# Attention scores issued in two skewed strip groups, row maxima in two bf16 pieces, and key products ahead of scores in one strip

### What is the reference?

```python
# L0
scores = jnp.einsum('bhqd,bhkd->bhqk', qh, kh) * scale
attn = jax.nn.softmax(scores, axis=-1)
out = jnp.einsum('bhqk,bhkd->bhqd', attn, vh)
...
# a1 and a2
a = jax.nn.softmax(jnp.einsum('bhsd,bhtd->bhst', q, k) * D ** (-0.5), axis=-1)
if causal:
    a = a * mask
o = jnp.einsum('bhst,bhtd->bhsd', a, v)
```

### What does the change do?

The scores of a unit are made in two groups at different times: strips 0 and 1 (the pair) one unit further ahead than strips 2 and 3 (the rest). VectorE reduces the pair of unit n+1 after the rest of unit n. The maxima are split into two bf16 pieces instead of three, so that one subtraction is left of two, and they have two buffers in turn. In a1 and a2 scores and key products are issued in one interleaved sequence in which strip 2 makes its key products first and its scores second; the transposed maxima go to bank 7 there, bank 6 in L0 as before.

```diff
@@ constants and buffers @@
-MAX_PARTS, MAX_WORDS = 4, 256
+MAX_PARTS, MAX_BUF, MAX_WORDS = 2, 136, 272
-        MX = max_rows[:, 0:4 * 32].rearrange("p (j w) -> p j w", j=4)
+        MX = [max_rows[:, MAX_BUF * k:MAX_BUF * k + 4 * 32].rearrange("p (j w) -> p j w", j=4) for k in range(2)]
-        def max_bank():
-            return key_bank(2).bitcast(BF16)
+        def max_bank(n):
+            return key_bank(2 if UNIT_OF[n][0] == "L0" else 3).bitcast(BF16)
@@ VectorE @@
-                def maxima(n):
-                    pp = 1 if nkeys(n) == P else 2
-                    width = 2 * MAX_PARTS // pp
-                    rows = MX[:, :, 0:2 * 2 * MAX_PARTS].rearrange("p j (s w) -> p j s w", w=width)
-                    high = MX_HIGH[:, 0:4 * 32].rearrange("p (j w) -> p j w", j=4)[:, :, 0:2 * 2 * MAX_PARTS].rearrange("p j (s w) -> p j s w", w=width)
-                    if n in (FIRST["a1"] + 2, FIRST["a2"] + 2):
-                        dve.wait_ge(sem["maxT_done"], n)
-                    for j, count in ((2, 2), (0, 2)) if UNIT_OF[n][0] == "L0" else ((3, 1), (2, 1), (0, 2)):
-                        dve.wait_ge(sem["s_done"], 4 * n + (1 if j == 3 else 4))
-                        src = ps[:, j:j + count, :]
-                        src = src.rearrange("p j (s k) -> p j s k", s=2) if pp == 1 else \
-                            src[:, :, 0:4 * KV].rearrange("p j (s k) -> p j s k", s=4)
-                        ins_ = dve.tensor_reduce(rows[:, j:j + count, :, 0], src, AX.X, ALU.max, negate=True)
-                        if j == (2 if UNIT_OF[n][0] == "L0" else 3):
-                            ins_.then_inc(sem["half_max"], 1)
-                        elif j == 2:
-                            ins_.then_inc(sem["value_max"], 1)
-                    step(ins_)
-                    step(dve.tensor_tensor(rows[:, :, :, 1], rows[:, :, :, 0], high[:, :, :, 0], ALU.subtract))
-                    if n == TOTAL_AT + 1:
+                def piece_width(n):
+                    return 2 * MAX_PARTS if nkeys(n) == P else MAX_PARTS
+                def raw_maxima(n):
+                    return MX[n % 2][:, :, 0:2 * 2 * MAX_PARTS].rearrange("p j (s w) -> p j s w", w=piece_width(n))
+                def reduced(n, j, count):
+                    src = ps[:, j:j + count, :]
+                    src = src.rearrange("p j (s k) -> p j s k", s=2) if nkeys(n) == P else \
+                        src[:, :, 0:4 * KV].rearrange("p j (s k) -> p j s k", s=4)
+                    return dve.tensor_reduce(raw_maxima(n)[:, j:j + count, :, 0], src, AX.X, ALU.max, negate=True)
+                def pair_maxima(n):
+                    dve.wait_ge(sem["pair_done"], 2 * n + 2)
+                    if n == TOTAL_AT + 2:
                         dve.tensor_scalar(mean_w[:], weight_sums(), 1.0 / (INNER * D), EPS, ALU.mult, ALU.max)
-                    dve.tensor_tensor(rows[:, :, :, 2], rows[:, :, :, 1], high[:, :, :, 1], ALU.subtract).then_inc(sem["max_ready"], 1)
+                    reduced(n, 0, 2).then_inc(sem["pair_max"], 1)
+                    if n == TOTAL_AT + 2:
+                        dve.wait_ge(sem["pair_max"], n + 1)
+                        dve.reciprocal(scale_w[:], mean_w[:]).then_inc(sem["scale_ready"], 1)
+                def rest_maxima(n):
+                    if UNIT_OF[n][0] == "L0":
+                        dve.wait_ge(sem["rest_done"], 2 * n + 2)
+                        reduced(n, 2, 2).then_inc(sem["half_max"], 1)
+                        dve.wait_ge(sem["half_max"], n + 1)
+                    else:
+                        dve.wait_ge(sem["rest_done"], 2 * n + 1)
+                        reduced(n, 3, 1).then_inc(sem["half_max"], 1)
+                        dve.wait_ge(sem["rest_done"], 2 * n + 2)
+                        reduced(n, 2, 1).then_inc(sem["value_max"], 1)
+                        dve.wait_ge(sem["value_max"], n - L0_UNITS + 1)
+                    rows = raw_maxima(n)
+                    pieces = MX_HIGH[:, MAX_BUF * (n % 2):MAX_BUF * (n % 2) + 4 * 32].rearrange("p (j w) -> p j w", j=4)[:, :, 0:2 * 2 * MAX_PARTS].rearrange(
+                        "p j (s w) -> p j s w", w=piece_width(n))
+                    dve.tensor_tensor(pieces[:, :, :, 1], rows[:, :, :, 0], pieces[:, :, :, 0], ALU.subtract).then_inc(sem["max_ready"], 1)
...
+                    pair_maxima(FIRST[a])
                     for i in range(count + (3 if a == "L0" else 2)):
                         if i < count:
-                            maxima(FIRST[a] + i)
-                        if FIRST[a] + i == TOTAL_AT + 1:
-                            dve.wait_ge(sem["max_ready"], TOTAL_AT + 2)
-                            dve.reciprocal(scale_w[:], mean_w[:]).then_inc(sem["scale_ready"], 1)
+                            rest_maxima(FIRST[a] + i)
+                        if i + 1 < count:
+                            pair_maxima(FIRST[a] + i + 1)
@@ TensorE @@
-                            ins_.then_inc(sem["s_done"], 1)
-                def scores(n):
-                    a = UNIT_OF[n][0]
-                    if a != "L0":
-                        if n >= FIRST[a] + 3:
-                            pe.wait_ge(sem["sums_read"], n - 2)
-                        scores_of(n, (3, 0, 1), 0)
-                        if n >= FIRST[a] + 3:
-                            pe.wait_ge(sem["os_ready"], n - 2 - L0_UNITS)
-                        scores_of(n, (2,), 0)
-                        scores_of(n, (3, 0, 1, 2), 1)
+                            ins_.then_inc(sem["pair_done" if j < 2 else "rest_done"], 1)
+                def scores(pair, rest):
+                    if pair is not None:
+                        pe.wait_ge(sem["pair_max"], pair)
+                    if pair == TOTAL_AT + 2:
+                        weights_total()
+                    if rest is None:
+                        scores_of(pair, (0, 1), 0)
+                        scores_of(pair, (0, 1), 1)
                         return
-                    scores_of(n, (0, 1), 0)
-                    if n >= FIRST[a] + 3:
-                        scores_of(n, (3,), 0)
-                        pe.wait_ge(sem["sums_read"], n - 2)
-                        scores_of(n, (2,), 0)
-                    else:
-                        scores_of(n, (2, 3), 0)
-                    scores_of(n, (0, 1, 3, 2), 1)
+                    if UNIT_OF[rest][0] != "L0":
+                        scores_of(rest, (3,), 0)
+                        scores_of(pair, (0, 1), 0)
+                        scores_of(rest, (2,), 0)
+                        scores_of(rest, (3,), 1)
+                        scores_of(pair, (0, 1), 1)
+                        scores_of(rest, (2,), 1)
+                        return
+                    if pair is not None:
+                        scores_of(pair, (0, 1), 0)
+                    scores_of(rest, (3,), 0)
+                    if rest >= FIRST["L0"] + 3:
+                        pe.wait_ge(sem["sums_read"], rest - 2)
+                    scores_of(rest, (2,), 0)
+                    if pair is not None:
+                        scores_of(pair, (0, 1), 1)
+                    scores_of(rest, (3, 2), 1)
...
-                        at = 2 * MAX_PARTS * t
-                        ins_ = pe.transpose(max_bank()[:, t * P:(t + 1) * P], MX_HIGH[:, at:at + P], identb[:])
+                        at = MAX_BUF * (n % 2) + 2 * MAX_PARTS * t
+                        ins_ = pe.transpose(max_bank(n)[:, t * P:(t + 1) * P], MX_HIGH[:, at:at + P], identb[:])
...
+                def scores_and_keys(pair, rest, n):
+                    a = UNIT_OF[n][0]
+                    if pair is not None:
+                        pe.wait_ge(sem["pair_max"], pair)
+                    if rest is not None and rest >= FIRST[a] + 3:
+                        pe.wait_ge(sem["sums_read"], rest - 2)
+                    for t in range(T):
+                        if rest is not None:
+                            scores_of(rest, (3,), t)
+                        if pair is not None:
+                            scores_of(pair, (0, 1), t)
+                        key_scores(n, (2,), t)
+                    if n > FIRST[a]:
+                        pe.wait_ge(sem["exp_done"], 2 * n)
+                    key_scores(n, (0, 1), 0)
+                    if rest is not None:
+                        if rest >= FIRST[a] + 3:
+                            pe.wait_ge(sem["os_ready"], rest - 2 - L0_UNITS)
+                        scores_of(rest, (2,), 0)
+                    pe.wait_ge(sem["maxT_ready"], n + 1)
+                    key_scores(n, (3,), 0)
+                    key_scores(n, (0, 1), 1)
+                    if rest is not None:
+                        scores_of(rest, (2,), 1)
+                    key_scores(n, (3,), 1)
                     shifts(n)
...
                         begun = n == n0 - 1 and a != "L0"
-                        third = n == n0 and a != "L0"
                         if n + 1 < n1 and not begun:
```

(35 more changed lines are left out.)

### What does the profiler show before the change?

How to read it: one execution, slowest core, us unless ns; L and a number is a source line. 1 busy time by engine, 2 the same in 40 slices (tenths; PEclk the granted TensorE clock), 3 DMA queues, 4 the chain that set the end, 5 groups by cost and what they waited for, 6 DMA issues and landing times.

```text
span 1043.2 us, 20705 instructions
## 1 busy us (share of the span) xinstructions
PE 987.8 (95%) x8447; PEld 710.8 (68%) x8455; DVE 520.2 (50%) x1294; ACT 438.4 (42%) x651; POOL 296.9 (28%) x470
## 2 busy tenths in 40 slices
PE   7888969999999999999999999999999999999997
PEld 5565636544467777757656656766766778999996
DVE  6688799966278898523253057883123234000000
ACT  5767568765455555441232245562122122122121
POOL 4035111111045555441230013775011011423211
PEclk9999989999999999999999999999999999999999
DMA  8500000000050100000000020006103146755500
GB/s 264 100 2 2 1 1 1 1 1 1 1 122 3 43 2 3 2 0 1 1 1 1 0 101 3 3 2 218 45 21 121 34 171 231 248 188 186 178 20 1
DMA packets 55359, 60.55 MB, mean 58 GB/s; under 512 B 23603, under 2 KB 47071, under 8 KB 55266
## 3 DMA queue, kind: packets, MB, share of 16 engines
q1 hardware_dynamic: 52322, 52.93, 16.2%
q0 software_dynamic: 2944, 6.30, 1.9%
HBM read 54.76 MB, written 7.21 MB: 59 GB/s over the span
## 4 chain that ended last, share of the span: by engine, by line
PE 79%; DVE 13%; ACT 3%; issue 2%; POOL 1%; DMA 1%; DVEq 0%; POOLq 0%; ACTq 0%
PE ps L2037 15%; PE ps L2358 11%; PE ps L2502 8%; PE ps L2515 8%; PE ps L1874 6%; PE ps L1914 4%; PE ps L1949 4%; PE ps L2436 3%; DVE max_rows L935 3%; PE ps L2171 2%; DVE small L1008 2%; PE ps L1871 2%; PE ps L1956 2%; PE ps L1812 2%; DVE small L825 2%
## 5 line engine op out<-in xcount | busy, mean ns | idle before, releaser
L935 DVE TENSOR_REDUCE max_rows<-ps 128x2 f32<-128x512 f32 (+2 forms) x176 | 149.7, 904 | 69.1 <-PE ps L1874 43.8
L2037 PE MATMUL ps<-r_w,r_k 128*128 128x256 f32 x512 | 113.2, 381 | 2.5 <-ACT r_k L1710 2.5
L2358 PE MATMUL ps<-r_a,r_w 128*128 128x512 f32 x256 | 112.0, 594 | 3.1 <-ACT r_a L1525 3.1
L2037 PEld LDWEIGHTS ps<-r_w,r_k 128*128 128x128 f32 x512 | 96.4, 190 | 18.6 <-issue 4.4
L1445 ACT ACTIVATE r_a<-ps 120x1024 f32<-120x1024 f32 (+1 forms) x80 | 77.5, 1021 | 64.9 <-PE ps L1922 64.9
L2358 PEld LDWEIGHTS ps<-r_a,r_w 128*128 128x128 f32 x256 | 48.2, 190 | 59.8 <-issue 56.0
L2502 PE MATMUL ps<-r_a,w_block 128*128 128x128 f32 x736 | 86.4, 275 | 1.0 <-ACT r_a L1774 1.0
L2502 PEld LDWEIGHTS ps<-r_a,w_block 128*128 128x128 f32 x736 | 85.6, 192 | 2.5 <-ACT r_a L1774 1.0
L1710 ACT ACTIVATE r_k<-ps,pvec 128x512 f32<-128x512 f32 x64 | 44.0, 687 | 101.0 <-PE ps L2358 101.0
L2515 PE MATMUL ps<-w_all,r_a 128*128 x368 | 83.2, 379 | 0.2 <-issue 0.2
L1782 ACT ACTIVATE r_a<-ps 128x512 f32<-128x512 f32 x46 | 27.5, 597 | 129.6 <-PE ps L2502 129.6
(11 more groups left out here) (276 smaller groups left out, 1771.7 us busy)
## 6 DMA issues: line engine op xcount, KB each, us to landing
w_block<-in_L_ffn_W SPq DMA_DIRECT2D x23, 1024.0 KB, 5.7
w_all<-in_L_ffn_W SPq DMA_DIRECT2D x8, 1024.0 KB, 9.6
r_w<-in_L_xattn_a_li_w SPq DMA_DIRECT2D x4, 1024.0 KB, 6.3
x_rows<-x_all SPq DMA_DIRECT2D x4, 512.0 KB, 3.0
x_rows<-r_a SPq DMA_DIRECT2D x4, 512.0 KB, 2.9
x_all<-in_x SPq DMA_DIRECT2D x3, 512.0 KB, 5.3
y_all<-in_L_ffn_w_gate SPq DMA_DIRECT2D x1, 1024.0 KB, 8.8
y_all<-in_L_ffn_w_up SPq DMA_DIRECT2D x1, 1024.0 KB, 11.2
```

What stands on the lines that cost most here:

```text
L935: ins_ = dve.tensor_reduce(rows[:, j:j + count, :, 0], src, AX.X, ALU.max, negate=True)
L2037: ins_ = pe.matmul(o[:, t // 2, (t % 2) * D:(t % 2 + 1) * D], src[:, c, t * P:(t + 1) * P], w[:, c, :], start=(c == 0), stop=(c == chunks ...
L2358: ins_ = pe.matmul(o, LI[a]["li2"][:, c, m * P:(m + 1) * P], FT3[:, c, :], start=(c == 0), stop=(c == KC - 1))
```

### How fast was the old version?

| | us |
|---|---|
| median of 3 runs | 1045.81 (1045.79 to 1046.24) |
| profiled execution: its time, its span | 1044.95, 1043.2 |
| PE, DVE, ACT, POOL busy in the span | 987.8, 520.2, 438.4, 296.9 |
| a1, 340 to 358 us: PE, DVE, ACT busy of 18.00 | 18.00, 14.92, 9.78 |
| a2, 650 to 668 us: PE, DVE, ACT busy of 18.00 | 18.00, 15.62, 9.68 |
| granted TensorE clock in both stretches | 1.00 |

### Faster or slower?

The kernel needs nearly the same time, 0.33% more.

The changed kernel takes 1048.58 us (median of 9 runs, 1047.94 to 1051.01), the kernel before 1045.81 us (9 runs beside them, 1044.4 to 1046.35). The ratio is 1.0033, with a 95% interval of 1.0025 to 1.0042: it is slower by a third of a per cent. The profiled execution took 1050.19 us with a span of 1048.3 us, so its trace holds about 1.6 us more than the median.

A forecast was written before the change was run, and what follows sets the result against it. The prediction took a loop between TensorE's scores and VectorE's reductions and read-out to bound the attentions. L0 -3, a1 -1.5 and a2 +1 sum to -3.5 us: 1042.3 us, between 1034 and 1048 us.

The forecast's parts named there:

- Step 1: Attentions: TensorE looks always busy, but its passes are tied to a loop through VectorE, 4.46 us per unit in L0.
- Step 2: L0: one subtraction, about 0.2 us with its gap, leaves the loop; 14 steady units give about 3 us.
- Step 3: a1: with strip 2's scores last, the loop takes about 4.5 us; 0.05 us less per unit, 1.5 us in a1.
- the named way to a slower kernel: a1 and a2: strip 2's last score 0.2 us later than reckoned; 46 units lose about 0.15 us each, about 1049 us.
- Step 4: a2: with more score records, a loss of about 1 us.

### Why was the prediction wrong?

The prediction said 3.5 us faster; the kernel became about 3 us slower (1048.58 against 1045.81 us), outside the range, which ended at 1048.

**The cause.** The change has three parts, and each was measured on top of the one before it, against the kernel before timed beside it. The maxima in two pieces alone saved 2.8 us (1042.52 against 1045.27). With the skewed strips and their two buffers on top (the changed kernel with its interleaving undone), the kernel took 1046.91 us at equal steady passes, so the skew cost 4.4 us (3.8 by the ratios, 1.0014 against 0.9978). This is the largest term, and the prediction had it at nothing. With the key products of a1 and a2 interleaved on top, the changed kernel took 2.8 us more than the kernel before instead of 1.6, so the interleaving cost 1.1 us by the medians and 2.0 by the ratios (1.0033 against 1.0014). With one wait moved and two products of one strip swapped with two of another, it saved 13.4 us (1033.51 against 1046.91).

The reason for this last part is a loop. As in the kernel before, TensorE waits for VectorE's read-out of the sums ahead of a pass's scores. New is that strip 2's two key products stand behind this wait as well, ahead of strip 2's scores. So one loop holds the read-out, four products of strip 2, its reduction, the subtraction, the pair's reduction and the next read-out. It takes 4.60 us in a1, where a pass of the kernel before took 4.545 us, and TensorE idles 0.50 us in each pass, 18.7 us in all (14.4 in a1, 4.3 in a2). With that wait moved behind strip 2's key products, which changed places with strip 3's scores, the kernel took 1033.51 us, 15 us less, and a pass of a1 4.27 us.

**Step 1, what bounds the attentions** (a loop through VectorE, while TensorE looks always busy). Right for L0, where the pass fell with VectorE's subtraction. Half right for a1: in the kernel before two limits were met at once. With 0.2 us taken from VectorE alone, a1 stayed at 4.545 us, so TensorE's chain held it. The forecast did name that chain and said that the interleaving shortens it. This was right (4.27 us a pass with TensorE busy throughout, once the wait was moved), but not for the reason given, that strip 2 ran alone for 0.86 us. In that time the kernel before issued key products of all four strips:

```profile
355.24 1.01 PE L1914 MATMUL ps<-r_q,r_k 32*128 32x256 f32 x12
```

In a pass of a1 of the changed kernel, 32 records of four strips were issued and ended within the 2.01 us up to the end of strip 2's last score, about what one strip's eight take in sequence (an estimate from the spacing of the records, 7 x 0.215 + 0.37 = 1.88 us). The Trainium skill's page "TensorEngine Tiling (Array Packing)", section "Key Properties", says that different tiles can load weights and multiply in parallel; the trace agrees.

**Step 2, L0 saves 0.2 us per unit, 3 us in all.** The saving itself was right: 4.27 us against 4.46 a unit, and 2.8 us in all where the two pieces were made alone. The sum did not arrive in the changed kernel, whose L0 ended 0.14 us later. Two of three reasons are the skew's, which was counted at nothing. The first read-out came 0.47 us later relative to the first reduction, since the skewed order begins with one more group. Two subtractions met a GpSimd operation and took 0.66 instead of 0.20 us, 0.9 us together. The third is that in this execution the granted clock was 0.66 from 85 to 90 us, where a pass took 6.30 us; in the kernel before the same pass took 5.35 us, and in the two other kernels with the skew, at a granted clock of 1.00, 5.08 us.

**Step 3, a1 saves 0.05 us per unit.** This is the step whose sign was wrong. The forecast had strip 2's last score about 2.0 us after the pass's start, and it ended after 2.01 us, so the named way to a slower kernel (that this score comes 0.2 us later) did not occur. In part that was luck: seven steps of 0.215 us and the last record's 0.37 give 1.88 us, and the first step took 0.32. The terms behind it were too small. From there to the reduction passed 0.06 us that was left out; the one-strip reduction took 0.73 us to the subtraction, not 0.6 (alone it took 0.69 us, while two in a row took 1.29 together in the kernel with the wait moved); and from the read-out's start to the next pass 0.59 us, not 0.5. The subtraction (0.09 to the next start) and the pair's reduction (1.13) were slightly shorter than reckoned. The sum is 4.61 us, where the forecast's own terms give 4.45 and it said about 4.5. A loop added up to 0.1 us cannot give the sign of a difference of 0.05 us. Over 28 passes the loss is 1.5 us; shorter first and last passes gave back 0.9, which leaves the 0.65 us that a1 lost between its first and its 31st read-out.

**Step 4, a2 loses 1 us.** Here the size was wrong and the place too. Its passes went from 4.875 to 4.90 us, 0.3 us in all, and its last passes gained that back. The loss in a2 was at its beginning, 2.7 us in this trace.

**What the prediction put at nothing: the beginnings.** It counted steady passes alone and gave no reason for leaving out the rest. This is the largest step that failed: the skew cost 4.4 us, of which the traces with and without it show 3.5: the beginnings of L0 (0.86 us), a1 (1.16) and a2 (1.19) and two passes of L0 with a subtraction held by GpSimd (0.86), less 0.58 us that came back inside a1 and a2. In a1 the first pass that makes sums has the following rows in the changed kernel:

```profile
290.53 0.27 PE L1927 MATMUL ps<-identb,max_rows 128*128 128x128 bf16 x2 [0.38 <-ACT r_a L1458]
291.50 0.49 PE L1887 MATMUL ps<-r_k,r_q 32*128 32x256 f32 x3 [0.70 <-DVE max_rows L933]
...
293.66 1.07 PE L1997 MATMUL ps<-r_a,onesf 128*32 128x256 f32 x16
```

In the kernel before:

```profile
290.43 0.27 PE L1907 MATMUL ps<-identb,max_rows 128*128 128x128 bf16 x2 [0.37 <-ACT r_a L1445]
...
291.25 1.19 PE L1914 MATMUL ps<-r_q,r_k 32*128 32x256 f32 x14 [0.55 <-ACT r_a L1445]
...
292.81 1.07 PE L1949 MATMUL ps<-r_a,onesf 128*32 128x256 f32 x16
```

Before, this pass had no scores to make; all of the third unit's had been made while TensorE waited for ScalarE anyway. Now the pass waits 0.70 us for VectorE's pair reduction and has scores of two units interleaved, so the sums start 0.75 us later counted from the transposes (3.13 against 2.38 us). VectorE then puts another unit's three reductions ahead of the read-out, which comes at 295.52 instead of 293.95 us. The same happens in a2. That its step there was 2.7 us goes with a granted clock of 0.66 from 635 to 640 us in this execution; with the interleaving undone and the clock at 1.00 there, the step was 1.2 us. The profiled execution is 1.6 us above the median.

What stays open: the parts of the 4.4 us were read from two traces only, one of which has a stretch of low clock in L0, and they add up to 3.5. Why a beginning costs what it does is read from these rows; no run took one of its waits away.

### What carries over to other kernels?

Place each wait directly ahead of the first instruction that needs it. What stands behind a wait that it doesn't need becomes part of the loop: here moving one wait past two key products of one strip, which changed places with two scores of another, was worth 15 us of 1048. When a kernel shows one engine fully busy in a loop of 4.5 us and another engine's result arriving at the same 0.1 us, treat both as limits: in a1, 0.2 us taken from one of them gave nothing. A change that reorders both must be added up from the last arrival of every term. Count the first and last passes of a deeper pipeline separately; three attentions of 16 to 32 units paid 4.4 us for one more stage of skew.

### What did the runs show of the hardware?

A tiny VectorE operation can be held by GpSimd for about half a microsecond. In L0 of the changed kernel (timeline, first GpSimd, then VectorE):

```profile
77.36 1.89 POOL L640 TENSOR_SCALAR y_all<-y_all 128x2048 f32<-128x2048 f32 x1
```

```profile
78.64 0.66 DVE L960 TENSOR_TENSOR max_rows<-max_rows 128x16 bf16<-128x16 f32 x1
```

The subtraction, on 16 elements in each partition, takes 0.20 us elsewhere. Here it ends at 79.30 us, just after GpSimd's operation ends at 79.25 us. It happened again at 98.18 us (0.66 us, behind a GpSimd operation from 96.89 to 98.78 us), and twice each in the kernels with the interleaving undone and with the wait moved, always at such an overlap. A third meeting in each of these two, 0.25 us before GpSimd's end, made it 0.29 and 0.30 us. With two pieces alone the two did not meet and all subtractions took 0.17 to 0.20 us. The reduction at 77.45 us, which reads PSUM beside the same GpSimd operation, kept its 1.16 us. The page "SBUF — State Buffer" of the Trainium skill, section "Who interferes with whom", says that a VectorE instruction with two SBUF inputs contends with a GpSimd instruction that reads SBUF, and that the shared ports are an exclusive lock. By that rule the subtraction, which has two SBUF inputs, waits for the end of GpSimd's operation; the trace agrees, as it ended 0.05 us after it.

The granted clock of TensorE fell to 0.66 in single stretches of 5 us, a mix of its two levels of 1.2 and 2.4 GHz: in the changed kernel right after TensorE had idled 1.24 us up to 85.7 us. In the kernel before the same place had an idle time of 1.58 us and kept 1.00; with two pieces alone it had 1.65 us and fell to 0.69; and with the interleaving undone or the wait moved it had the same 1.24 us and kept 1.00. So this is not an effect of the change that these runs could show, but the pass there took 6.30 us against 5.08 at the full clock, which puts more than 1 us of uncertainty on a trace where the passes differ by 0.05 us.
